# Two layer norms of a feed-forward stage change engines and share one root and one reciprocal

## The chip, the cores and the metric

The kernel runs on one core of a Trainium2 chip. The metric is the device time of one execution in microseconds, as the median of several runs; lower is better.

## What is computed

The network has 50,000 nodes and 12,500 edges with 128 features each. A first message-passing layer (L0) is followed by a graph transformer (L1) of three layers. The part that the change touches is the second half of each of those three layers, the feed-forward part:

```python
h = _layernorm(h + attn @ Wo[l] + bo[l], ln1_g[l], ln1_b[l])
ffn = jax.nn.relu(h @ W1[l] + b1[l]) @ W2[l] + b2[l]
h = _layernorm(h + ffn, ln2_g[l], ln2_b[l])
```

Here `_layernorm` subtracts the mean of a row's 128 features, divides by the square root of the variance plus 1e-5, multiplies by a gain and adds an offset. W1 is 128x256, W2 is 256x128. All data are 32-bit floats. After the third layer the result is added to the node features that came out of L0 (`x1_tab`).

## The kernel before

The nodes are cut into 98 tiles (NT) of 512 rows. A tile is an array of 128 partitions by 4 blocks of 128 features: each partition holds four rows, and row statistics run along the free dimension. The program goes through these stages: a sort of the edges, the message stage of L0, the update stage of L0, and then three times an attention stage (over 25 chunks of edges, with gathers and scatters by GpSimd) and a feed-forward stage over the 98 tiles.

Each engine has its own program. In the feed-forward stage each runs a function `step(i, s)` once per step of a software pipeline: `tile_at(i, s, lag)` gives the tile that is `lag` steps behind the newest one, and the blocks inside `step` are written in the order in which that engine executes them. A loop of four steps is the hardware loop's body. Engines agree through semaphores: `done(g)` is the count after tile g, `freed(g, depth)` the count that shows that a buffer of a ring of `depth` is free again. Nothing schedules the work but this written order.

For one tile the stage does the following. SyncE loads the rows (`n_in`) from `y_tab`. VectorE makes the row statistics (four BATCH_NORM_STATS2 in `stats`, line 1242, four BATCH_NORM_AGGREGATE in `mean_var`, line 1248). ScalarE takes the root (`std`, line 909), VectorE the reciprocal (`rstd`, line 1253) and the normalised rows `n_norm` (`normalise`, four TENSOR_SCALAR, line 1258, from SBUF to SBUF). TensorE transposes the four blocks (`turn`, line 745); ScalarE copies the result to `n_T` with gain and offset (line 1010). TensorE multiplies with W1 in two halves into PSUM banks 2 and 3, or 4 and 5 for odd tiles (line 843); ScalarE writes the two rectified halves `n_relu` (line 993). TensorE then adds, for each block, the transposed `n_T` and the two products with W2 in bank 6 or 7 (lines 854 to 856). VectorE makes the statistics of that bank, ScalarE the root, VectorE the reciprocal and the product minus mean times reciprocal (`shift`, a SCALAR_TENSOR_TENSOR of 128x4 from `n_mv` and `n_rs`, line 1265). ScalarE normalises from PSUM (`norm`, four ACTIVATE, line 915) into `n_norm2`. GpSimd multiplies by the gain (`n_scaled`, line 629) and adds the offset (line 637); in the last layer it adds the offset at line 633 and the rows of `x1_tab` of the tile before at line 645. SyncE stores the result, twice in the first two layers (`h_tab`, `y_tab`) and once to the output in the last.

The lags before: the second statistics stand six steps behind the first, GpSimd's work six (seven for line 645), the store nine and its landing ten.

Of the kernel before, what the change touches and what calls it, by code (L numbers as in the profile page):

```python
# [21 lines left out]
ALU = mybir.AluOpType  # L22
ACT = mybir.ActivationFunctionType
# [12 lines left out]
def build(nc, x, src, dst, edge_attr, W_msg, b_msg, W_upd, b_upd, gamma, beta, Wemb, Wq, bq, Wk, bk,  # L36
# [21 lines left out]
    with ctx:  # L58
# [92 lines left out]
        f = node | named("f", ["hidden", "relu", "ffn", "shifted"])  # L151
# [127 lines left out]
        n_sh3 = ring("n_sh3", [P, R])  # L279
        n_norm3 = [t[:, 0, :].rearrange("p (j f) -> p j f", j=R) for t in n_relu]  # L280
# [46 lines left out]
        def chunks(eng, step, ahead=0):  # L327
            steps(eng, EC, 6, step, 4, ahead)

# [9 lines left out]
        def _(sp):  # L339
# [94 lines left out]
            def layer(l, is_last):  # L434
# [11 lines left out]
                def step(i, s):  # L446
# [5 lines left out]
                    t = tile_at(i, s, 5)  # L452
# [4 lines left out]
                    t = tile_at(i, s, 9)  # L457
# [11 lines left out]
                    t = tile_at(i, s, 10)  # L469
# [3 lines left out]
                pipeline(sp, 11, step)  # L473
# [7 lines left out]
        def _(pool):  # L481
# [134 lines left out]
            def layer(l, is_last):  # L616
# [7 lines left out]
                def step(i, s):  # L624
                    t = tile_at(i, s, 6)
# [13 lines left out]
                    t = tile_at(i, s, 7)  # L639
# [7 lines left out]
                pipeline(pool, 10, step)  # L647
# [7 lines left out]
        def _(pe):  # L655
# [133 lines left out]
            for k in ("hidden", "ffn"):  # L789
                pe.sem_inc(f[k], NT + SEED)  # L790

            def layer(l, is_last):
# [40 lines left out]
                def step(i, s):  # L833
                    t = tile_at(i, s, 1)
                    if t:
                        turn(f, g0 + (4 * t[0] + t[1]), t[1], n_norm[t[1]])
                    t = tile_at(i, s, 2)
                    if t:
                        g, q = g0 + (4 * t[0] + t[1]), t[1]
                        pe.wait_ge(f["turned_copy"], done(g))  # L840
                        pe.wait_ge(f["relu"], freed(g, 2))
                        for k in range(2):
                            mm = pe.matmul(bank(2 + 2 * (q % 2) + k), w1[:, k * P:(k + 1) * P], n_T[q][:, :],  # L843
                                           start=True, stop=True)
                        mm.then_inc(f["hidden"], 1)
                    t = tile_at(i, s, 4)
                    if t:
# [3 lines left out]
                        pe.wait_ge(f["normed2"], freed(g, 2))  # L851
                        for j in range(R):
                            o, c = blocks(6 + q % 2)[:, j, :], slice(j * P, (j + 1) * P)
# [4 lines left out]
                pipeline(pe, 10, step)  # L858
# [7 lines left out]
        def _(act):  # L866
# [95 lines left out]
            def layer(l, is_last):  # L962
# [24 lines left out]
                def step(i, s):  # L987
                    t = tile_at(i, s, 3)
                    if t:
                        g, q = g0 + (4 * t[0] + t[1]), t[1]  # L990
                        act.wait_ge(f["hidden"], done(g))
                        for k in range(2):
                            ins = act.activation(n_relu[q][:, k, :], bank(2 + 2 * (q % 2) + k), ACT.Relu,  # L993
                                                 bias=folded[:, 3 + k:4 + k])
                        ins.then_inc(f["relu"], 1)
                    t = tile_at(i, s, 6)
                    if t:
                        g, q = g0 + (4 * t[0] + t[1]), t[1]
                        std(f, "2", g, q, n_mv2, n_sd2)
                        act.wait_ge(f["result"], freed(g, 4))  # L1000
                        norm(f, "2", g, blocks(6 + q % 2), n_norm2[q], n_sh2[q], n_rs2[q])
                    t = tile_at(i, s, 0)
                    if t:
                        std(f, "", g0 + (4 * t[0] + t[1]), t[1], n_mv, n_sd)
                    t = tile_at(i, s, 1)
# [6 lines left out]
                pipeline(act, 10, step)  # L1012
# [7 lines left out]
        def _(dve):  # L1020
# [313 lines left out]
            def layer(l, is_last):  # L1334
# [69 lines left out]
                def step(i, s):  # L1404
                    t0, t1, t6 = (tile_at(i, s, lag) for lag in (0, 1, 6))
# [48 lines left out]
```

## Time and profile before

| | |
|---|---|
| median of 3 runs | 4286.03 us (4283.62 to 4292.93) |
| span of the profiled execution | 4595.4 us |
| VectorE busy | 3351.4 us, 73% of the span |
| TensorE busy | 2923.0 us, 64% |
| GpSimd busy | 2627.7 us, 57% |
| ScalarE busy | 1855.9 us, 40% |
| mean granted clock of TensorE | 0.833 of full speed |

For the profiled execution no time is shown beside its span of 4595.4 us, so the span stands for it; it is 7% above the median of the runs without a profile. Durations of instructions are read from the profiled execution. Starts and durations are in microseconds from the span's beginning; a busy TensorE is not TensorE at its peak, since ends of matmuls are modelled. In the timeline several equal instructions in a row are merged into one row with their count.

### The profile page before, as it was taken

To read this page: it belongs to the slowest core of one execution; us is meant where nothing else is said; L and a number is where in the kernel's file an instruction comes from. 1 tells how busy PE (TensorE), PEld (TensorE's weight loads), DVE (VectorE), ACT (ScalarE), POOL (GpSimd) and SP (SyncE) were. 2 spreads that over 40 slices of the span, in tenths; PEclk is the share of its full clock that TensorE was granted. 3 is DMA by queue.
4 is the path that set the end of the run, shared out by engine and by line. 5 is a ranking of instruction groups with operands and counts; after the bars stand their busy time and mean duration, and the time that the engine had idled before them with its cause. 6 is when DMAs were issued, how large, how long until landed. Compare 5 with 4: busy or idle time off the path is not lost. (4 is left out here: it accounts for less than half of the span.)

```text
span 4595.4 us, 69031 instructions
## 1 busy us (share of the span) xinstructions
PE 2923.0 (64%) x13911; PEld 1966.3 (43%) x13911; DVE 3351.4 (73%) x12708; ACT 1855.9 (40%) x4331; POOL 2627.7 (57%) x2400
## 2 busy tenths in 40 slices
PE   6624444677775555488884545588885445577776
PEld 1203333455553333266663323366663223355554
DVE  8845565799995555589984555599994545699997
ACT  1201011577774111176673111267663111356655
POOL 3645555566665676444545766454455766466666
PEclk9965555899998766699997767699997677799999
DMA  6133332466663111144442111144442111244443
GB/s 232 55 111 85 90 90 65 157 213 213 216 214 129 38 41 42 43 142 148 146 151 92 37 42 40 48 148 151 148 146 81 39 39 44 67 126 130 127 126 111
DMA packets 283005, 501.44 MB, mean 109 GB/s; under 512 B 58180, under 2 KB 63540, under 8 KB 282644
## 3 DMA queue, kind: packets, MB, share of 16 engines
q1 hardware_dynamic: 241300, 426.94, 27.7%
q0 software_dynamic: 41600, 73.38, 6.0%
q8 instruction: 32, 0.52, 0.0%
q14 instruction: 73, 0.60, 0.0%
HBM read 248.09 MB, written 257.59 MB: 110 GB/s over the span
## 5 line engine op out<-in xcount | busy, mean ns | idle before, releaser
L915 ACT ACTIVATE n_norm<-ps,n_sh,n_rs 128x128 f32<-128x128 f32 x1568 | 589.2, 456 | 602.0 <-DVE n_sh L1265 599.3
L629 POOL TENSOR_TENSOR n_scaled<-n_norm,g_row 128x512 f32<-128x512 f32 x294 | 374.7, 1275 | 720.6 <-ACT n_norm L915 720.6
L1258 DVE TENSOR_SCALAR n_norm<-n_in,n_mv,n_rs 128x128 f32<-128x128 f32 x1176 | 699.7, 654 | 34.9
L843 PE MATMUL ps<-n_T,w 128*128 128x512 f32 x1176 | 558.5, 598 | 0.0
L551 POOL DMA_INDIRECT rows_a<-h_tab,idx_a x300 | 317.3, 1058 | 270.1 <-issue 178.3
L745 PE MATMUL ps<-ident,n_norm 128*128 128x128 f32 x1568 | 255.8, 287 | 330.9 <-DVE n_norm L1258 318.4
L855 PE MATMUL ps<-w,n_relu 128*128 128x128 f32 x2352 | 454.7, 275 | 0.0
L856 PE MATMUL ps<-w,n_relu 128*128 128x128 f32 x2352 | 454.7, 275 | 0.0
L562 POOL DMA_INDIRECT y_tab<-upd,idx_c x300 | 325.5, 1085 | 165.1 <-issue 90.6
L819 PE MATMUL ps<-e_aT,wk 128*128 128x512 f32 x150 | 124.8, 926 | 441.1 <-ACT e_bT L978 267.5
L855 PEld LDWEIGHTS ps<-w,n_relu 128*128 128x128 f32 x2352 | 355.4, 191 | 65.1 <-issue 59.6
L993 ACT ACTIVATE n_relu<-ps,folded 128x512 f32<-128x512 f32 x588 | 375.8, 704 | 13.8 <-PE ps L843 13.5
L1242 DVE BATCH_NORM_STATS2 n_bn<-ps 128x6 f32<-128x128 f32 x1568 | 341.5, 280 | 42.0 <-issue 19.0
L856 PEld LDWEIGHTS ps<-w,n_relu 128*128 128x128 f32 x2352 | 357.1, 192 | 0.0
L1248 DVE BATCH_NORM_AGGREGATE n_mv<-n_bn 128x2 f32<-128x6 f32 x3136 | 298.4, 156 | 68.7 <-DVE n_bn L1242 2.1
L551 POOL DMA_INDIRECT rows_b<-h_tab,idx_b x300 | 296.1, 987 | 91.4 <-issue 89.6
L745 PEld LDWEIGHTS ps<-ident,n_norm 128*128 128x128 f32 x1568 | 173.7, 143 | 390.7 <-issue 309.3
L854 PE MATMUL ps<-ident,n_T 128*128 128x128 f32 x1176 | 320.8, 273 | 6.7 <-ACT n_norm L915 6.7
L637 POOL TENSOR_TENSOR n_out<-n_scaled,b_row 128x512 f32<-128x512 f32 x196 | 264.5, 1350 | 65.6 <-POOL n_scaled L629 65.6
L1366 DVE SCALAR_TENSOR_TENSOR e_kq<-ps,folded,e_key 128x512 f32<-128x512 f32 x75 | 56.0, 747 | 310.8 <-ACT e_key L981 280.6
L909 ACT ACTIVATE n_sd<-n_mv,eps 128x4 f32<-128x4 f32 x784 | 245.3, 313 | 89.4 <-DVE n_mv L1248 87.3
L1242 DVE BATCH_NORM_STATS2 n_bn<-n_in 128x6 f32<-128x128 f32 x1176 | 247.0, 273 | 29.4 <-DMA n_in<-y_tab 29.4
(184 smaller groups left out, 6812.7 us busy)
## 6 DMA issues: line engine op xcount, KB each, us to landing
n_in<-y_tab SPq DMA_DIRECT2D x294, 256.0 KB, 2.7
h_tab<-n_out SPq DMA_DIRECT2D x196, 256.0 KB
y_tab<-n_out SPq DMA_DIRECT2D x196, 256.0 KB
n_in<-in_x SPq DMA_DIRECT2D x194, 256.0 KB
msg_tab<-b_upd_wide SPq DMA_DIRECT2D x98, 256.0 KB
n_add<-msg_tab SPq DMA_DIRECT2D x98, 256.0 KB, 2.7
x_tab<-n_out SPq DMA_DIRECT2D x98, 256.0 KB
h_tab<-n_h SPq DMA_DIRECT2D x98, 256.0 KB, 2.2
```

Of the source, the lines that this page charges most:

```text
L551: pool.indirect_dma_start(out=rows[q][:, j, :], out_offset=None, in_=t[:, :], in_offset=bass.IndirectOffsetOnAxis(ap=ix[q][:, j:j + 1], ax ...
L562: pool.indirect_dma_start(out=out_tab[:, :], out_offset=bass.IndirectOffsetOnAxis(ap=idx_c[q][:, j:j + 1], axis=0), in_=upd[q][:, j, :], i ...
L629: pool.tensor_tensor(out=n_scaled[q][:, :, :], in0=n_norm2[q][:, :, :], in1=wide(g2_row), op=ALU.mult).then_inc(f["scaled"], 1)
L745: tr = pe.transpose(blocks(q % 2)[:, j, :], rows[:, j, :], ident[:, :])
L843: mm = pe.matmul(bank(2 + 2 * (q % 2) + k), w1[:, k * P:(k + 1) * P], n_T[q][:, :], start=True, stop=True)
L854: pe.matmul(o, n_T[q][:, c], ident[:, :], start=True, stop=False, is_transpose=True)
L855: pe.matmul(o, n_relu[q][:, 0, c], w2[:, 0, :], start=False, stop=False)
L856: mm = pe.matmul(o, n_relu[q][:, 1, c], w2[:, 1, :], start=False, stop=True)
L915: ins = act.activation(out_rows[:, j, :], rows[:, j, :], ACT.Identity, bias=sh[:, j:j + 1], scale=rs[:, j:j + 1])
L993: ins = act.activation(n_relu[q][:, k, :], bank(2 + 2 * (q % 2) + k), ACT.Relu, bias=folded[:, 3 + k:4 + k])
L1242: ins = dve.bn_stats(bn[:, j, :], src_blocks[:, j, :])
L1258: ins = dve.tensor_scalar(normed[:, j, :], rows[:, j, :], mv[:, j, 0:1], rs[:, j:j + 1], ALU.subtract, ALU.mult)
```

## The change

All of it lies in the feed-forward stage of the three layers.

- VectorE no longer normalises the first time. It computes a short product (`f_sh`, SCALAR_TENSOR_TENSOR of 128x4), and ScalarE normalises from SBUF (`n_in` to `n_norm`, four ACTIVATE).
- ScalarE no longer normalises the second time. VectorE does it with four TENSOR_SCALAR from PSUM to SBUF (`n_norm2`); the second short product goes.
- One root on ScalarE and one reciprocal on VectorE serve the first norm of tile n and the second norm of tile n-6 at once: `f_mv`, `f_sd` and `f_rs` hold both as halves, 128x8 where there were two of 128x4 (function `batch`).
- The first layer's hidden halves lie in banks 2 and 3 alone, with a semaphore step for each half; the second product gets four banks (4 to 7) where it had two.
- The lags grow: transposes at 2, copy at 3, hidden product and rectifier at 4, second product at 5, second statistics at 6, second norm at 7, GpSimd at 8 and 9, store at 11, landing at 12. TensorE's written order becomes hidden product, second product, transposes.
- The load of a tile's rows now waits for ScalarE's first norm of the tile four before, as that is what reads `n_in` last.

```diff
+        def batch(i, s, lag):
+
+            b = item_at(i, s, lag, 4, NB)
+            if not b:
+                return None
+            first = not isinstance(b[0], int) or 4 * b[0] + b[1] < NT
+            second = not isinstance(b[0], int) or 4 * b[0] + b[1] >= 6
+            return 4 * b[0] + b[1], b[1], slice(0 if first else 1, 2 if second else 1), first, second
...
                 def step(i, s):
-                    t = tile_at(i, s, 1)
-                    if t:
-                        turn(f, g0 + (4 * t[0] + t[1]), t[1], n_norm[t[1]])
-                    t = tile_at(i, s, 2)
+                    t = tile_at(i, s, 4)
                     if t:
                         g, q = g0 + (4 * t[0] + t[1]), t[1]
                         pe.wait_ge(f["turned_copy"], done(g))
-                        pe.wait_ge(f["relu"], freed(g, 2))
+                        pe.wait_ge(f["relu"], freed(g, 1))
                         for k in range(2):
-                            mm = pe.matmul(bank(2 + 2 * (q % 2) + k), w1[:, k * P:(k + 1) * P], n_T[q][:, :],
-                                           start=True, stop=True)
-                        mm.then_inc(f["hidden"], 1)
-                    t = tile_at(i, s, 4)
+                            pe.matmul(bank(2 + k), w1[:, k * P:(k + 1) * P], n_T[q][:, :],
+                                      start=True, stop=True).then_inc(f["hidden"], 1)
+                    t = tile_at(i, s, 5)
...
+                    t = tile_at(i, s, 2)
+                    if t:
+                        turn(f, g0 + (4 * t[0] + t[1]), t[1], n_norm[t[1]])
...
                 def step(i, s):
+                    b = batch(i, s, 1)
+                    if b:
+                        n, q, part, first, second = b
+                        if first:
+                            act.wait_ge(f["mean_var"], done(g0 + n))
+                        if second:
+                            act.wait_ge(f["mean_var2"], done(g0 + n - 6))
+                        act.activation(f_sd[q][:, part, :], f_mv[q][:, part, :, 1], ACT.Sqrt, bias=eps[:, 0:1]
+                                       ).then_inc(f["stds"], 1)
...
+                    t = tile_at(i, s, 1)
+                    if t:
+                        g, q = g0 + (4 * t[0] + t[1]), t[1]
+                        act.wait_ge(f["shift1"], l * NT + (4 * t[0] + t[1]) + 1)
+                        act.wait_ge(f["turned"], freed(g, 4))
+                        for j in range(R):
+                            ins = act.activation(n_norm[q][:, j, :], n_in[q][:, j, :], ACT.Identity,
+                                                 bias=f_sh[q][:, j:j + 1], scale=f_rs[q][:, 0, j:j + 1])
+                        ins.then_inc(f["normed"], 1)
...
                     if t6:
                         g6, q6 = g0 + (4 * t6[0] + t6[1]), t6[1]
                         dve.wait_ge(f["ffn"], done(g6))
-                        stats(f, "2", g6, blocks(6 + q6 % 2), n_bn2[q6])
-                        mean_var(f, "2", g6, n_bn2[q6], n_mv2[q6])
+                        stats(f, "2", g6, blocks(4 + q6), n_bn2[q6])
+                    if b:
+                        n, qb, part, first, second = b
+                        dve.wait_ge(f["stds"], l * NB + n + 1)
+                        dve.reciprocal(f_rs[qb][:, part, :], f_sd[qb][:, part, :]).then_inc(f["rstds"], 1)
...
                     if t1:
-                        g1, q1 = g0 + (4 * t1[0] + t1[1]), t1[1]
-                        rstd(f, "", g1, q1, n_sd, n_rs)
-                        dve.wait_ge(f["rstd"], done(g1))
-                        normalise(f, g1, n_in[q1], n_norm[q1], n_mv[q1], n_rs[q1], 4)
+                        q1 = t1[1]
+                        dve.wait_ge(f["rstds"], l * NB + (4 * t1[0] + t1[1]) + 1)
+                        dve.scalar_tensor_tensor(f_sh[q1][:, :], f_mv[q1][:, 0, :, 0], -1.0, f_rs[q1][:, 0, :],
+                                                 ALU.mult, ALU.mult).then_inc(f["shift1"], 1)
                     if t6:
-                        rstd(f, "2", g6, q6, n_sd2, n_rs2)
-                        shift(f, "2", g6, n_mv2[q6], n_rs2[q6], n_sh2[q6])
+                        mean_var(f, "2", g6, n_bn2[q6], f_mv[(q6 + 6) % 4][:, 1, :, :])
+                    if t7:
+                        g7, q7 = g0 + (4 * t7[0] + t7[1]), t7[1]
+                        k7 = (q7 + 6) % 4
+                        dve.wait_ge(f["rstds"], l * NB + (4 * t7[0] + t7[1]) + 7)
+                        dve.wait_ge(f["result"], freed(g7, 4))
+                        for j in range(R):
+                            ins = dve.tensor_scalar(n_norm2[q7][:, j, :], blocks(4 + q7)[:, j, :],
+                                                    f_mv[k7][:, 1, j, 0:1], f_rs[k7][:, 1, j:j + 1],
+                                                    ALU.subtract, ALU.mult)
+                        ins.then_inc(f["normed2"], 1)
```

On VectorE, in the middle of the feed-forward stage, one step stood before like this (`BN_STATS` and `BN_AGGR` are the statistics; `ps` is PSUM):

```order
L1242 BN_STATS n_bn<-ps 128x6 x4
L1248 BN_AGGR n_mv<-n_bn 128x2 x4
L1242 BN_STATS n_bn<-n_in 128x6 x4
L1253 RECIPROCAL n_rs<-n_sd 128x4
L1258 TENSOR_SCALAR n_norm<-n_in,n_mv,n_rs 128x128 x4
L1253 RECIPROCAL n_rs<-n_sd 128x4
L1265 SCALAR_TENSOR_TENSOR n_sh<-n_mv,n_rs 128x4
L1248 BN_AGGR n_mv<-n_bn 128x2 x4
```

and stands now like this (a step of the changed kernel, with its own line numbers):

```order
L1264 BN_STATS n_bn<-ps 128x6 x4
L1435 REGISTER_ALU
L1436 RECIPROCAL f_rs<-f_sd 128x8
L1264 BN_STATS n_bn<-n_in 128x6 x4
L1444 SCALAR_TENSOR_TENSOR f_sh<-f_mv,f_rs 128x4
L1270 BN_AGGR f_mv<-n_bn 128x2 x4
L1452 REGISTER_ALU
L1454 TENSOR_SCALAR n_norm<-ps,f_mv,f_rs 128x128 x4
L347 REGISTER_ALU
L1270 BN_AGGR f_mv<-n_bn 128x2 x4
```

The four TENSOR_SCALAR read PSUM instead of `n_in`, one reciprocal of eight columns stands for two of four, and the short product now comes before the second aggregation and the norm, not at the end.

On ScalarE the same step stood before like this:

```order
L993 ACTIVATE n_relu<-ps,folded 128x512 x2
L909 ACTIVATE n_sd<-n_mv,eps 128x4
L915 ACTIVATE n_norm<-ps,n_sh,n_rs 128x128 x4
L908 REGISTER_ALU
L909 ACTIVATE n_sd<-n_mv,eps 128x4
L1010 ACTIVATE n_T<-ps,folded,layer_cols 128x512
```

and stands now like this:

```order
L1008 ACTIVATE f_sd<-f_mv,eps 128x8
L1013 REGISTER_ALU
L1015 ACTIVATE n_T<-ps,folded,layer_cols 128x512
L1021 ISA
L1022 ACTIVATE n_relu<-ps,folded 128x512
L1021 REGISTER_ALU
L1022 ACTIVATE n_relu<-ps,folded 128x512
L1028 REGISTER_ALU
L1029 REGISTER_ALU
L1031 ACTIVATE n_norm<-n_in,f_sh,f_rs 128x128 x4
```

The norm reads `n_in` in SBUF instead of PSUM and is the last work of the step; one root of the two is gone, and each rectified half has its own wait.

## Rows read from the trace of the kernel before

**Rows 1.** Stretch of layer 1: busy PE, PEld, DVE, ACT, POOL; clock; DMA share; GB/s.

```profile
2000.00:2440.00 440.00, 381.57 (x2326) 282.36 (x2325) 397.20 (x1910) 306.89 (x747) 218.73 (x167) 1.00 0.43 147
```

**Rows 2.** Groups by line, 2000 to 2440 us (layer 1) and 4050 to 4540 (layer 3).

```profile
L629 POOL TENSOR_TENSOR n_scaled<-n_norm,g_row 128x512 f32<-128x512 f32 x83 | 105.7, 1274 | 193.4 <-ACT n_norm L915 193.4
...
L629 POOL TENSOR_TENSOR n_scaled<-n_norm,g_row 128x512 f32<-128x512 f32 x80 | 102.0, 1275 | 176.6 <-ACT n_norm L915 176.6
```

**Rows 3.** Timeline, SyncE's queue: first loads of layers 1 and 3, first weight load after layer 1.

```profile
1934.84 24.46 SPq L451 DMA_DIRECT2D n_in<-y_tab  x10
...
2470.98 0.36 SPq L440 DMA_DIRECT2D wq<-in_L_gnn_Wq  x1
...
3970.05 1.75 SPq L451 DMA_DIRECT2D n_in<-y_tab  x4
```

**Rows 4.** Timeline, VectorE, one tile of layer 1 (start, length, engine, line, operation).

```profile
2208.23 0.86 DVE L1242 BATCH_NORM_STATS2 n_bn<-ps 128x6 f32<-128x128 f32 x4
...
2209.53 0.84 DVE L1242 BATCH_NORM_STATS2 n_bn<-n_in 128x6 f32<-128x128 f32 x4
...
2210.57 2.10 DVE L1258 TENSOR_SCALAR n_norm<-n_in,n_mv,n_rs 128x128 f32<-128x128 f32 x4
...
2212.80 0.16 DVE L1265 SCALAR_TENSOR_TENSOR n_sh<-n_mv,n_rs 128x4 f32<-128x4 f32 x1
2213.08 0.38 DVE L1248 BATCH_NORM_AGGREGATE n_mv<-n_bn 128x2 f32<-128x6 f32 x4
2213.38 0.86 DVE L1242 BATCH_NORM_STATS2 n_bn<-ps 128x6 f32<-128x128 f32 x4
```

**Rows 5.** Timeline, layer 3: GpSimd's operations of a step; VectorE's statistics, one norm block.

```profile
4204.61 1.27 POOL L629 TENSOR_TENSOR n_scaled<-n_norm,g_row 128x512 f32<-128x512 f32 x1 [2.40 <-ACT n_norm L915]
4206.07 1.29 POOL L633 TENSOR_TENSOR n_norm<-n_scaled,b_row 128x512 f32<-128x512 f32 x1 [0.18 <-POOL n_scaled L629]
4207.32 1.26 POOL L645 TENSOR_TENSOR n_out<-n_norm,n_add 128x512 f32<-128x512 f32 x1
...
4204.49 0.84 DVE L1242 BATCH_NORM_STATS2 n_bn<-n_in 128x6 f32<-128x128 f32 x4
...
4206.15 1.30 DVE L1258 TENSOR_SCALAR n_norm<-n_in,n_mv,n_rs 128x128 f32<-128x128 f32 x1
```

**Rows 6.** Timeline, update stage: the short product beside a GpSimd addition.

```profile
1308.84 1.22 DVE L1265 SCALAR_TENSOR_TENSOR n_sh<-n_mv,n_rs 128x4 f32<-128x4 f32 x1
...
1308.70 1.34 POOL L600 TENSOR_TENSOR n_scaled<-n_norm,beta_row 128x512 f32<-128x512 f32 x1 [0.34 <-POOL n_norm L596]
```

**Rows 7.** Timeline, TensorE, the same tile of layer 1.

```profile
2207.67 0.65 PE L745 MATMUL ps<-ident,n_norm 128*128 128x128 f32 x4 [0.53 <-DVE n_norm L1258]
2208.16 1.88 PE L843 MATMUL ps<-n_T,w 128*128 128x512 f32 x4
2209.87 0.27 PE L854 MATMUL ps<-ident,n_T 128*128 128x128 f32 x1
...
2210.43 0.27 PE L854 MATMUL ps<-ident,n_T 128*128 128x128 f32 x1
```

**Rows 8.** Timeline, message stage: VectorE reads blocks from PSUM; then the next group.

```profile
353.23 1.12 DVE L1234 SCALAR_TENSOR_TENSOR upd<-ps,e_rc,b_upd_row 128x128 f32<-128x128 f32 x4
354.27 0.86 DVE L1181 BATCH_NORM_STATS2 n_bn<-n_in 128x6 f32<-128x128 f32 x4
```

**Rows 9.** Timeline, start of layer 1: norm blocks from SBUF while GpSimd is idle.

```profile
1939.76 1.12 DVE L1258 TENSOR_SCALAR n_norm<-n_in,n_mv,n_rs 128x128 f32<-128x128 f32 x4
```

**Rows 10.** Timeline, GpSimd in layer 1: the second addition and its idle time.

```profile
2195.14 1.39 POOL L637 TENSOR_TENSOR n_out<-n_scaled,b_row 128x512 f32<-128x512 f32 x1 [0.34 <-POOL n_scaled L629]
```

**Rows 11.** Line 915, ScalarE: duration in ns, least, median, most; from PSUM, from SBUF.

```profile
L915 ACT ACTIVATE n_norm<-ps,n_sh,n_rs x1568: 447/457/465, 838.8 to 4580.1; 128x128 f32<-128x128 f32 x196
L915 ACT ACTIVATE n_relu<-n_out,n_sh,n_rs x196: 479/517/539, 857.7 to 1441.3; 128x128 f32<-128x128 f32 x196
```

**Rows 12.** DMA issues by line: size, microseconds to landing.

```profile
n_in<-y_tab SPq DMA_DIRECT2D x294, 256.0 KB, 2.7
```

More of the change, by code:

```diff
@@ L472, in step @@
                         sp.sem_inc(f["stored"], 1)
-                pipeline(sp, 11, step)
+                pipeline(sp, 13, step)
             with sp.Fori(0, L - 1) as l:
@@ L646, in step @@
                                            in1=n_add[q][:, :, :], op=ALU.add).then_inc(f["result"], 1)
-                pipeline(pool, 10, step)
+                pipeline(pool, 13, step)
             with pool.Fori(0, L - 1) as l:
@@ L788, in _ @@
             pe.sem_inc(a["score"], EC + SEED)
-            for k in ("hidden", "ffn"):
-                pe.sem_inc(f[k], NT + SEED)
+            pe.sem_inc(f["ffn"], NT + SEED)
             def layer(l, is_last):
@@ L857, in step @@
                         mm.then_inc(f["ffn"], 1)
-                pipeline(pe, 10, step)
+                    t = tile_at(i, s, 2)
+                    if t:
+                        turn(f, g0 + (4 * t[0] + t[1]), t[1], n_norm[t[1]])
+                pipeline(pe, 13, step)
             with pe.Fori(0, L - 1) as l:
@@ L987, in step @@
                 def step(i, s):
-                    t = tile_at(i, s, 3)
[L989 to L1005, printed above, removed]
+                    b = batch(i, s, 1)
[7 more added lines that the diff above has]
+                                       ).then_inc(f["stds"], 1)
+                    t = tile_at(i, s, 3)
                     if t:
@@ L1011, in step @@
                                        scale=layer_cols[:, VG1:VG1 + 1]).then_inc(f["turned_copy"], 1)
-                pipeline(act, 10, step)
+                    t = tile_at(i, s, 4)
+                    if t:
+                        n, g, q = 4 * t[0] + t[1], g0 + (4 * t[0] + t[1]), t[1]
+                        for k in range(2):
+                            act.wait_ge(f["hidden"], 2 * (l * NT + n) + (k + 1))
+                            ins = act.activation(n_relu[q][:, k, :], bank(2 + k), ACT.Relu,
+                                                 bias=folded[:, 3 + k:4 + k])
+                        ins.then_inc(f["relu"], 1)
+                    t = tile_at(i, s, 1)
+                    if t:
+                        g, q = g0 + (4 * t[0] + t[1]), t[1]
[5 more added lines that the diff above has]
+                        ins.then_inc(f["normed"], 1)
+                pipeline(act, 13, step)
             with act.Fori(0, L - 1) as l:
@@ L1404, in step @@
                 def step(i, s):
-                    t0, t1, t6 = (tile_at(i, s, lag) for lag in (0, 1, 6))
+                    t0, t1, t6, t7 = (tile_at(i, s, lag) for lag in (0, 1, 6, 7))
+                    b = batch(i, s, 1)
                     if t6:
```

25 lines of the change are left out of this document (15 added, 10 removed).

## The prediction

> **What bounds the kernel now.** I read the busy time by stretch first, then the groups by line, then the timelines of the engines in one tile, and last the places where a row is much longer than its neighbours of the same kind.
>
> In layer 1's feed-forward stage VectorE is busy 397 of 440 us, TensorE 382, ScalarE 307 and GpSimd 219, at full granted clock [rows 1]. In these 440 us 83 tiles pass, in 490 us of layer 3 80 [rows 2]: 5.30 and 6.13 us per tile. Layer 1's stage lasts 2470.98 - 1934.84 = 536.1 us, layer 3's from 3970.05 to the span's end, 625.4 us [rows 3]. So 98 tiles make 519.5 and 600.3 us, and 16.6 and 25.1 us are filling and draining. Layer 2 is layer 1's copy in the program and is counted like it.
>
> VectorE is the busiest engine, but not all of that is work. Its four norm blocks take 2.10 us in a tile of layer 1 [rows 4], while the same four take 1.12 us where GpSimd is idle [rows 9]. The timeline of layer 3 shows why: a block that starts at 4206.15 in GpSimd's addition (4206.07 to 4207.36) ends at 4207.45, 1.30 us long [rows 5]. It is held until the addition ends, and then gets in although GpSimd's next addition is booked from 4207.32. Statistics beside an addition are not lengthened: four take 0.84 us in the first one [rows 5], as they do in [rows 4]. So the norm from SBUF to SBUF is what VectorE and GpSimd fight over, and layer 3, with three additions instead of two, pays more.
>
> Below VectorE lies TensorE: transposes 0.49 us, hidden product 1.71, second product four times 0.56, together 4.44 us per tile by the starts [rows 7]. That is the floor under anything that the change can give.
>
> **What the change does to a tile.** (1) VectorE loses the four norm blocks from SBUF and one reciprocal; it gets four blocks from PSUM and a reciprocal of eight columns. No row shows TENSOR_SCALAR of a 128x128 block from PSUM. The nearest reads PSUM with a column factor too and takes 354.27 - 353.23 = 1.04 us for four, 1.12 to the end of the last [rows 8], just what the old blocks take undisturbed [rows 9]. The bounds are 0.20 us a block (statistics from PSUM, 0.86 us for four, [rows 4]) and 0.34, one block's whole length in [rows 8] with no overlap. I take 0.26, as that row has the nearest operands. The Trainium skill, VectorE: DVE Perf Modes, section "The TRN2 errata — SBUF-src ops pay a fixed extra latency per instruction", speaks against the swap: it gives an fp32 operation 120 fixed cycles from PSUM against 58 from SBUF and half the speed, by my estimate 131 ns more a block. The rows show no such step, 1.12 us for four blocks either way; by the rule the sum below would be 154 us smaller and the time 4173.
>
> (2) The short product stays on VectorE but stands elsewhere. It is a SCALAR_TENSOR_TENSOR with two inputs in SBUF, and this kind is held too: 1.22 us for four columns, ending at 1310.06 where GpSimd's addition ends at 1310.04 [rows 6]. Before, it came when GpSimd was idle, 0.16 us [rows 4]. Now GpSimd begins when VectorE's second norm ends, and the short product comes about 2 us after that (aggregation 0.30, second statistics 0.80, reciprocal 0.16, first statistics 0.77). That is inside GpSimd's second addition. So a new wait takes the old one's place, and it closes a loop: short product, aggregation, second norm, GpSimd's additions, short product. Its length is a tile's time. Layers 1 and 2: release 0.02 [rows 6], to the aggregation 0.12, aggregation 0.30 [rows 4], norm 1.12 [rows 8], handing over 0.18, addition 1.27, gap 0.34 [rows 5, 10], second addition 1.27 (the 1.39 in that row holds the wait for a norm block): **4.62 us**. Layer 3: the gap is 0.18 and the second addition 1.29 [rows 5], and I let the short product in before the third as in that row: **4.49 us**. Queued behind the held product stand the second aggregation, the norm and, through it, GpSimd; ScalarE's first norm waits for it as well. Without any hold VectorE's own work would be about 3.7 us.
>
> (3) ScalarE loses one root of 0.3 us, and its norm reads SBUF at 517 ns a block instead of 457 [rows 11], 0.24 us more a tile. It was busy 307 us for 83 tiles, 3.7 each [rows 1]; it stays there, and the 4.49 us above cover it.
>
> (4) TensorE does the same work in another order. The single pair of hidden banks makes the next hidden product wait for ScalarE's rectifying: 1.71 us of product and 1.14 for two halves, even one after the other, are under 3.1. Four banks for the second product only loosen a wait. Free while the tile takes 4.49; without that cover this chain would still be below TensorE's floor.
>
> (5) SyncE issues the same transfers. A load now waits for ScalarE's norm of four tiles before and stands behind stores that lag two steps more; both come due some two steps, 9 us, before VectorE reads, and the landing takes 2.7 us [rows 12]. I cost it at nothing; it would count if those 9 us went below 2.7.
>
> (6) Two more steps of draining per layer: between 0 and two tiles' times of 4.6; I take 6 us, as a draining step has less to do.
>
> **The sum.** Layers 1 and 2: 98 x 4.62 + 16.6 + 6 = 475.4 instead of 536.1, 60.7 us saved in each. Layer 3: 98 x 4.49 + 25.1 + 6 = 471.1 instead of 625.4, 154.3 us. Together 276 us of the span of 4595.4. That execution stands 7% above the median of 4286.03, and no row says where; I scale the saving by 4286/4595 = 0.933 to 257 us: **4030 us**. Unscaled it would be 4010.
>
> **The rivals.**
> - *The short product slips through* and TensorE sets the pace at 4.44 in all layers. For it: VectorE could reach it in the gap between two additions. Against: that needs it 0.2 us earlier each time, and TensorE's own pace would place it inside the addition. Saved 2 x 78.4 + 159.2 = 316 us, scaled 295: 3991. Chance 0.12.
> - *The norm from PSUM is dearer*, 0.34 a block: 0.32 us a tile, 94 us of the saving, 4117. For it: the different source. Chance 0.15.
> - *A second hold in layer 3.* If the PSUM norm is held as well, it waits out the third addition, 0.84 us a tile, 82 us: 4105. If the short product itself loses its place to the third addition, 1.26 us, 123 us: 4144. The Trainium skill, SBUF — State Buffer, section "SBUF: two separate sides", says that only VectorE operations in a two-port mode or with two SBUF inputs wait for GpSimd. No row here shows a norm from PSUM beside an addition. Against: the block that got in between [rows 5]. Chance 0.08.
> - *The change moves the wait and no more*: loads or stores become the pace near 5.3 us. Nothing in the rows asks for it. 4286, chance 0.04.
> - *Slower.* Place: VectorE's second norm. If in every layer one of its four blocks is held for an addition as in [rows 5], 1.30 instead of 0.26, the loop grows by 1.04 us, 306 us over 294 tiles, 30 more than saved: 4314. It decides from 0.94 us a tile on. Against: in the loop above both additions of layers 1 and 2 are over when the norm runs. Chance, with like mishaps, 0.06.
>
> **How the numbers follow.** My forecast has 0.55. The range goes from the TensorE floor, unscaled (3970), to just above the second hold in layer 3 (4150); outside lie no change, slower, and the dearest PSUM norm. A measurement of this kernel tells 0.2%, some 9 us, from no change. Faster than that 0.90, within it 0.04, slower 0.06.
>
> **What would show it.** In the new profile: the tile's time 4.6 us in layers 1 and 2 and 4.5 in layer 3; the first norm on ScalarE near 0.5 us a block; PSUM norm blocks at 0.26 us spacing and none over 0.4; the short product with a mean near 1 us, ending with GpSimd's second addition; TensorE idle below 0.3 us a tile. It is wrong if the PSUM blocks are long, if layer 3 keeps more than 5 us a tile, or if VectorE waits for ScalarE's root.

## The result, and the profile after

The changed kernel takes 3965.97 us, median of 4 runs (3964.12 to 3968.18). The kernel before, beside it on the same chip, takes 4288.05 (4283.62 to 4292.93). The ratio is 0.9249, 95% interval 0.9238 to 0.9259: 322 us faster, where 257 were forecast, and 4 us below the low end of the range.

The two stretches of 320 us inside layer 1's and layer 3's feed-forward stages, in the columns of [rows 1], from the changed kernel:

```profile
1820.00:2140.00 320.00, 320.00 (x2050) 246.59 (x2049) 302.09 (x1611) 286.56 (x586) 186.41 (x146) 1.00 0.54 180
3580.00:3900.00 320.00, 320.00 (x2019) 243.97 (x2018) 320.00 (x1575) 270.44 (x574) 270.44 (x215) 1.00 0.59 177
```

TensorE, which idled 58 of 440 us in [rows 1], is now busy throughout both. In layer 3 VectorE is too, so busy time alone doesn't say which of the two sets the pace.

SyncE's queue in the changed kernel shows where the stages begin and end, as in [rows 3]:

```profile
1748.87 1.29 SPq L466 DMA_DIRECT2D n_in<-y_tab  x3
2203.32 0.36 SPq L455 DMA_DIRECT2D wq<-in_L_gnn_Wq  x1
2621.94 1.29 SPq L466 DMA_DIRECT2D n_in<-y_tab  x3
3076.26 0.34 SPq L455 DMA_DIRECT2D wq<-in_L_gnn_Wq  x1
3492.50 1.75 SPq L466 DMA_DIRECT2D n_in<-y_tab  x4
```

Layers 1 and 2 last 454.4 and 454.3 us; layer 3, to the span's end at 3962.4, 469.9. The forecast, before it was scaled, had 475.4, 475.4 and 471.1. So layer 3 came out as worked out, and layers 1 and 2 came out 21 us better each.

Groups by line in the changed kernel, with the columns of [rows 2]: the first four from 1820 to 2140 us (layer 1), the last two from 3580 to 3900 us (layer 3):

```profile
L1031 ACT ACTIVATE n_norm<-n_in,f_sh,f_rs 128x128 f32<-128x128 f32 x294 | 120.6, 482 | 1.6 <-DVE f_sh L1444 0.8
...
L1454 DVE TENSOR_SCALAR n_norm<-ps,f_mv,f_rs 128x128 f32<-128x128 f32 x294 | 97.7, 390 | 0.0
...
L644 POOL TENSOR_TENSOR n_scaled<-n_norm,g_row 128x512 f32<-128x512 f32 x73 | 92.8, 1271 | 108.4 <-DVE n_norm L1454 108.4
...
L1444 DVE SCALAR_TENSOR_TENSOR f_sh<-f_mv,f_rs 128x4 f32<-128x4 f32 x73 | 50.1, 686 | 0.0
...
L644 POOL TENSOR_TENSOR n_scaled<-n_norm,g_row 128x512 f32<-128x512 f32 x71 | 90.4, 1273 | 36.5 <-DVE n_norm L1454 36.5
...
L1444 DVE SCALAR_TENSOR_TENSOR f_sh<-f_mv,f_rs 128x4 f32<-128x4 f32 x72 | 79.1, 1098 | 0.0
```

Line 644 gives the pace: 320/73 = 4.38 us per tile in layer 1; layer 3 has 71 or 72 tiles in the window, 4.47 by the starts below, where before had 5.30 and 6.13 [rows 2]. The short product, 0.16 us before [rows 4], has a mean of 686 ns in layer 1 and 1098 in layer 3: it is held, as forecast, but in layer 1 not always. The timeline of layer 1 shows both cases. VectorE, some of its rows over two tiles:

```profile
1999.77 1.03 DVE L1454 TENSOR_SCALAR n_norm<-ps,f_mv,f_rs 128x128 f32<-128x128 f32 x3
...
2002.70 1.18 DVE L1444 SCALAR_TENSOR_TENSOR f_sh<-f_mv,f_rs 128x4 f32<-128x4 f32 x1
2003.80 0.37 DVE L1270 BATCH_NORM_AGGREGATE f_mv<-n_bn 128x2 f32<-128x6 f32 x4
2004.09 1.33 DVE L1454 TENSOR_SCALAR n_norm<-ps,f_mv,f_rs 128x128 f32<-128x128 f32 x4
...
2007.25 0.14 DVE L1444 SCALAR_TENSOR_TENSOR f_sh<-f_mv,f_rs 128x4 f32<-128x4 f32 x1
...
2009.81 0.30 DVE L1264 BATCH_NORM_STATS2 n_bn<-ps 128x6 f32<-128x128 f32 x1 [0.60 <-PE ps L866]
```

GpSimd in the same stretch (first operation, then the addition that it is followed by):

```profile
2000.99 1.27 POOL L644 TENSOR_TENSOR n_scaled<-n_norm,g_row 128x512 f32<-128x512 f32 x1 [1.74 <-DVE n_norm L1454]
2002.59 1.27 POOL L652 TENSOR_TENSOR n_out<-n_scaled,b_row 128x512 f32<-128x512 f32 x1 [0.34 <-POOL n_scaled L644]
2005.60 1.27 POOL L644 TENSOR_TENSOR n_scaled<-n_norm,g_row 128x512 f32<-128x512 f32 x1 [1.74 <-DVE n_norm L1454]
2007.21 1.32 POOL L652 TENSOR_TENSOR n_out<-n_scaled,b_row 128x512 f32<-128x512 f32 x1 [0.34 <-POOL n_scaled L644]
2009.11 1.27 POOL L644 TENSOR_TENSOR n_scaled<-n_norm,g_row 128x512 f32<-128x512 f32 x1 [0.58 <-DVE n_norm L1454]
```

The product at 2002.70 comes 0.11 us into the second operation and ends with it (2003.88 against 2003.86). That tile takes 2005.60 - 2000.99 = 4.61 us, the loop of the prediction. The next product, at 2007.25, gets in at the boundary: it takes 0.14, the second operation is 1.32 long instead of 1.27, and the tile takes 3.51. In the middle of layer 1's stage (60 us off at each end) the product is held in 60 of 77 tiles: 60 at 4.61 and 17 at 3.51 make a mean of 4.37, TensorE's pace. All 17 that slip through start 1.82 or 1.83 us after the end of the norm before; four that start there are held, and so is every later one. So an early start is needed and doesn't decide alone: in layer 2 17 slip and 8 that start there are held, and in a second profile of the changed kernel (told with the last experiment) 18 slip and 24 are held in layer 1.

Layer 3, VectorE and below it GpSimd:

```profile
3700.71 1.10 DVE L1444 SCALAR_TENSOR_TENSOR f_sh<-f_mv,f_rs 128x4 f32<-128x4 f32 x1
...
3702.02 1.33 DVE L1454 TENSOR_SCALAR n_norm<-ps,f_mv,f_rs 128x128 f32<-128x128 f32 x4
```

```profile
3700.52 1.27 POOL L648 TENSOR_TENSOR n_norm<-n_scaled,b_row 128x512 f32<-128x512 f32 x1 [0.18 <-POOL n_scaled L644]
3701.75 1.27 POOL L660 TENSOR_TENSOR n_out<-n_norm,n_add 128x512 f32<-128x512 f32 x1
...
3704.99 1.27 POOL L648 TENSOR_TENSOR n_norm<-n_scaled,b_row 128x512 f32<-128x512 f32 x1 [0.18 <-POOL n_scaled L644]
```

The product ends with the second operation (3701.81 against 3701.79) and gets in before the third, though that one is booked from 3701.75. The norm from PSUM starts at 3702.02, inside the third operation (3701.75 to 3703.02), and its first three blocks run beside it; the four take 1.33 us, the same as in layer 1 at 2004.09, where GpSimd is idle: it is not held. The Trainium skill, SBUF — State Buffer, section "SBUF: two separate sides", has VectorE and GpSimd exclude each other only where VectorE's operation runs in a two-port mode or has two SBUF inputs. The trace agrees on both kinds: the product with two SBUF inputs is held (in 79 of 79 tiles in the middle of layer 3's stage, with a length of 1.1 us instead of 0.14), the norm from PSUM is not.

### The profile page after: what moved, and what is told of

It is laid out like the page before. It is cut to its first block, busy times and chain, and to the rows that moved or that the text cites. A ratio compares the mean times of both kernels' runs of the same rounds, so it can differ in the third digit from the quotient of the medians.

```text
span 3962.4 us, 69406 instructions
## 1 busy us (share of the span) xinstructions
PE 2888.3 (73%) x13911; PEld 1978.0 (50%) x13911; DVE 3113.5 (79%) x12432; ACT 1908.0 (48%) x4055; POOL 2591.6 (65%) x2400
## 4 chain that ended last, share of the span: by engine, by line
PE 38%; POOL 25%; issue 19%; DVE 11%; DMA 3%; ACT 2%; POOLq 1%; DVEq 0%; SPq 0%; ACTq 0%
PE ps L854 13%; POOL rows_b L566 9%; POOL y_tab L577 7%; PE ps L866 7%; PE ps L865 7%; POOL rows_a L566 6%; PE ps L760 3%; PE ps L864 3%; DVE n_bn L1264 2%; DVE n_norm L1280 2%; PE ps L765 2%; POOL msg_tab L577 2%; PE ps L767 2%; DVE n_sh L1287 2%; ACT n_norm L928 2%
## 5 line engine op out<-in xcount | busy, mean ns | idle before, releaser
L1031 ACT ACTIVATE n_norm<-n_in,f_sh,f_rs 128x128 f32<-128x128 f32 x1176 | 482.8, 482 | 57.8 <-DVE f_sh L1444 54.3
L1022 ACT ACTIVATE n_relu<-ps,folded 128x512 f32<-128x512 f32 x588 | 393.1, 684 | 49.4 <-PE ps L854 40.0
L1454 DVE TENSOR_SCALAR n_norm<-ps,f_mv,f_rs 128x128 f32<-128x128 f32 x1176 | 391.0, 390 | 0.1
L566 POOL DMA_INDIRECT rows_a<-h_tab,idx_a x300 | 296.1, 987 | 143.9 <-issue 82.3
L760 PE MATMUL ps<-ident,n_norm 128*128 128x128 f32 x1568 | 241.3, 277 | 86.0 <-ACT n_norm L1031 63.7
L827 PE MATMUL ps<-ident,rows_a 128*128 128x128 f32 x300 | 77.5, 409 | 300.2 <-DMA rows_b<-h_tab,idx_b 300.2
L652 POOL TENSOR_TENSOR n_out<-n_scaled,b_row 128x512 f32<-128x512 f32 x196 | 251.1, 1281 | 65.1 <-POOL n_scaled L644 63.5
L854 PEld LDWEIGHTS ps<-n_T,w 128*128 128x128 f32 x1176 | 202.2, 192 | 147.5 <-issue 144.8
L611 POOL TENSOR_TENSOR n_norm<-n_norm,gamma_row 128x512 f32<-128x512 f32 x98 | 126.4, 1290 | 199.8 <-ACT n_norm L928 199.8
L1416 DVE RECIPROCAL e_rinv<-e_rden 128x512 f32<-128x512 f32 x75 | 251.5, 3353 | 2.6
```

The lines of the kernel that those rows point to most:

```text
L566: pool.indirect_dma_start(out=rows[q][:, j, :], out_offset=None, in_=t[:, :], in_offset=bass.IndirectOffsetOnAxis(ap=ix[q][:, j:j + 1], ax ...
L760: tr = pe.transpose(blocks(q % 2)[:, j, :], rows[:, j, :], ident[:, :])
L854: pe.matmul(bank(2 + k), w1[:, k * P:(k + 1) * P], n_T[q][:, :], start=True, stop=True).then_inc(f["hidden"], 1)
L1022: ins = act.activation(n_relu[q][:, k, :], bank(2 + k), ACT.Relu, bias=folded[:, 3 + k:4 + k])
L1031: ins = act.activation(n_norm[q][:, j, :], n_in[q][:, j, :], ACT.Identity, bias=f_sh[q][:, j:j + 1], scale=f_rs[q][:, 0, j:j + 1])
L1454: ins = dve.tensor_scalar(n_norm2[q7][:, j, :], blocks(4 + q7)[:, j, :], f_mv[k7][:, 1, j, 0:1], f_rs[k7][:, 1, j:j + 1], ALU.subtract, AL ...
```

## The experiments

**The kernel before, profiled again.** The profiled execution of before stood 7% above the median, and the prediction scaled its sum by that. Where do those 309 us lie?

> The kernel before, unchanged, for a second profile. Theory: the 309 us by which the first profile's span (4595.4) exceeded the median lay in the stages with gathers alone (message stage 508 us, attention 485, 485, 478), and the feed-forward stages are as long in undisturbed runs as in that profile. Then this span is near 4285 us, the message stage near 390, attention near 418, and the feed-forward stages 536, 536 and 625 us. Rival: the excess was spread over the span in proportion, as the prediction's factor 0.933 assumed; then the feed-forward stages are near 500, 500 and 583 us.

This execution took 4290.1 us, its span 4288.4. SyncE's queue:

```profile
1754.35 0.82 SPq L451 DMA_DIRECT2D n_in<-y_tab  x2
...
2290.80 0.36 SPq L440 DMA_DIRECT2D wq<-in_L_gnn_Wq  x1
...
3663.01 1.28 SPq L451 DMA_DIRECT2D n_in<-y_tab  x3
```

Layer 1's feed-forward stage lasts 536.4 us, layer 3's 625.3: to 0.3 us what [rows 3] show. The stage of the messages, which gathers rows, takes 391.4 instead of 508.0, the three attention stages 421.0, 420.3 and 416.2 instead of 485.5, 484.8 and 477.9. Together that is 307 us, the whole difference of the two spans (4595.4 and 4288.4). The first execution was longer in the stages that gather and nowhere else, and the feed-forward saving counts one to one. What disturbed them no row shows.

**The lags, the banks and the shared root, norms on their old engines.** Edit to the changed kernel (VectorE gets the old norm at lag 1 and the product at lag 7):

```diff
-                    t = tile_at(i, s, 1)
+                    t = tile_at(i, s, 7)
...
-                            ins = act.activation(n_norm[q][:, j, :], n_in[q][:, j, :], ACT.Identity,
-                                                 bias=f_sh[q][:, j:j + 1], scale=f_rs[q][:, 0, j:j + 1])
+                            ins = act.activation(n_norm2[q][:, j, :], blocks(4 + q)[:, j, :], ACT.Identity,
+                                                 bias=f_sh[q][:, j:j + 1], scale=f_rs[(q + 6) % 4][:, 1, j:j + 1])
...
```

> The changed kernel with the wider lags, the new banks, TensorE's new order and the shared root and reciprocal, but the two norms back on their old engines: VectorE normalises the first time from SBUF, ScalarE the second from PSUM. Theory (the gain comes from taking the SBUF norm off VectorE, where GpSimd's additions hold it): little gain, 4200 to 4300 us, tiles near 5.1 us in layers 1 and 2 and 6 us in layer 3, norm blocks with a mean of 0.6 us or more. Rival (the lags and banks give the gain): 3970 to 4050 us.

Measured: 4278.08 us, 0.9962 (0.9946 to 0.9978). The stages take 528.8, 528.2 and 623.5 us, 7.6, 7.6 and 1.8 less than before. VectorE in layer 1:

```profile
2103.83 2.18 DVE L1446 TENSOR_SCALAR n_norm<-n_in,f_mv,f_rs 128x128 f32<-128x128 f32 x4
...
2109.11 2.12 DVE L1446 TENSOR_SCALAR n_norm<-n_in,f_mv,f_rs 128x128 f32<-128x128 f32 x4
```

The four blocks take 2.12 to 2.18 us, as in [rows 4]. As long as VectorE's norm reads SBUF, the hold stays, and the rest of the change is worth 0.4%.

**The swap alone**, on the kernel before with its lags, banks and two roots:

```diff
-                        act.wait_ge(f["result"], freed(g, 4))
-                        norm(f, "2", g, blocks(6 + q % 2), n_norm2[q], n_sh2[q], n_rs2[q])
+                    t = tile_at(i, s, 1)
+                    if t:
+                        g, q = g0 + (4 * t[0] + t[1]), t[1]
+                        act.wait_ge(f["shift2"], done(g))
...
+                            ins = act.activation(n_norm[q][:, j, :], n_in[q][:, j, :], ACT.Identity,
+                                                 bias=n_sh2[q][:, j:j + 1], scale=n_rs[q][:, j:j + 1])
...
```

> The kernel before with only the two norms swapped: old lags, old banks, two roots and two reciprocals. Theory (the swap gives the gain): 3990 to 4110 us, tiles of 4.4 to 4.9 us; what is left against the changed kernel is waiting from step to step, since ScalarE's norm, the transposes and the copy now follow one another in one step. Rival (the lags and banks give the gain): above 4200 us.

Measured: 4317.28 us, 1.0043 (1.0027 to 1.0059). I had looked for 3990 to 4110, so this missed. Stages: 570.2, 569.6, 577.7. Layer 3 gains 48 us and layers 1 and 2 lose 34 each; every layer takes 5.50 to 5.52 us a tile. ScalarE in layer 1, and below it TensorE:

```profile
2101.49 1.26 ACT L993 ACTIVATE n_relu<-ps,folded 128x512 f32<-128x512 f32 x2 [0.94 <-PE ps L843]
...
2102.83 1.64 ACT L1006 ACTIVATE n_norm<-n_in,n_sh,n_rs 128x128 f32<-128x128 f32 x4
...
2107.00 1.27 ACT L993 ACTIVATE n_relu<-ps,folded 128x512 f32<-128x512 f32 x2 [0.94 <-PE ps L843]
...
2108.35 1.64 ACT L1006 ACTIVATE n_norm<-n_in,n_sh,n_rs 128x128 f32<-128x128 f32 x4
```

```profile
2104.60 0.65 PE L745 MATMUL ps<-ident,n_norm 128*128 128x128 f32 x4 [0.92 <-ACT n_norm L1006]
2105.08 1.88 PE L843 MATMUL ps<-n_T,w 128*128 128x512 f32 x4
```

These rows close a loop through two engines: ScalarE's norm (2102.83 to 2104.47), 0.13 to the transposes at 2104.60, the hidden product queued behind them (2105.08 to 2106.96), 0.04 to the rectifying at 2107.00, 1.35 to the norm of the next tile at 2108.35: 5.52 us. In the old lags the transposes and the norm that feeds them stand in one step, and TensorE's written order puts the hidden product, which doesn't need that norm, behind them. With the norm on VectorE the same order cost 0.53 us of TensorE's time [rows 7]; with ScalarE, which also rectifies, it closes.

**The swap with the new banks**, the old lags and order kept (edit on the kernel just told):

```diff
-                        pe.wait_ge(f["relu"], freed(g, 2))
+                        pe.wait_ge(f["relu"], freed(g, 1))
...
-                            o, c = blocks(6 + q % 2)[:, j, :], slice(j * P, (j + 1) * P)
+                            o, c = blocks(4 + q)[:, j, :], slice(j * P, (j + 1) * P)
...
```

> The kernel before with the two norms swapped and with the changed kernel's banks (one pair for the hidden halves, four for the second product), but with the old lags, TensorE's old order and two roots. Theory (both banks and lags are needed to take a chain out of the single step): the banks free TensorE's second product from VectorE's norm, but ScalarE's norm, transposes, copy and the root that follows VectorE's statistics still run within one step, so a tile takes 4.6 to 5.3 us: 4010 to 4230 us. Rival (the banks alone were what the swap lacked): near the changed kernel, 3966 to 4000 us. Other rival (only the lags matter): no faster than the run with the swap alone, 4300 us.

Measured: 4307.0 us, 1.0046 (1.0028 to 1.0064); stages 570.2, 570.0, 576.4, so the 4010 to 4230 that I had looked for was missed too. The new banks alone mend nothing: TensorE waits 0.9 us for ScalarE's norm in each of 81 tiles in the middle of layer 1, as it did with the old ones. By elimination, what opens the loop is what the change has besides: the lags, with the new written order on TensorE and ScalarE and the semaphore step for each hidden half. The shared root is told apart from these further down; these three are not told apart from each other.

**Two banks instead of four for the second product**, all else as changed:

```diff
-                        pe.wait_ge(f["normed2"], freed(g, 4))
+                        pe.wait_ge(f["normed2"], freed(g, 2))
...
-                            o, c = blocks(4 + q)[:, j, :], slice(j * P, (j + 1) * P)
+                            o, c = blocks(4 + q % 2)[:, j, :], slice(j * P, (j + 1) * P)
...
```

VectorE's statistics and second norm read the same two banks.

> The changed kernel with two PSUM banks for the second product, as before, instead of four; all else as changed. Theory (lags and banks are worth something only together with the swap, by keeping one step's chain from closing within the step): TensorE's second product then waits for VectorE's norm of two tiles before, which runs in the same step, so tiles grow to 4.6 to 5.2 us: 4010 to 4200 us. Rival (the banks are needless): 3966 us within 10.

Measured: 4394.61 us, 1.0251 (1.0232 to 1.027), slower than before and beyond the 4010 to 4200 that I had looked for. VectorE, and below it TensorE, in layer 1:

```profile
2100.57 0.89 DVE L1264 BATCH_NORM_STATS2 n_bn<-ps 128x6 f32<-128x128 f32 x4 [2.25 <-PE ps L866]
...
2102.57 1.33 DVE L1454 TENSOR_SCALAR n_norm<-ps,f_mv,f_rs 128x128 f32<-128x128 f32 x4
...
2106.44 0.89 DVE L1264 BATCH_NORM_STATS2 n_bn<-ps 128x6 f32<-128x128 f32 x4 [2.25 <-PE ps L866]
```

```profile
2103.96 0.33 PE L864 MATMUL ps<-ident,n_T 128*128 128x128 f32 x1 [1.27 <-DVE n_norm L1454]
```

The second product of tile n needs the bank that VectorE frees with the norm of tile n-2; that norm stands behind the statistics of tile n-1, and those wait for the product of n-1. So the two engines take turns: 5.87 us for this tile (2100.57 to 2106.44), 5.89 in the mean of layer 1. The prediction called the four banks a wait merely loosened; they are worth some 430 us.

**A root and a reciprocal for each half again**, all else as changed:

```diff
-                        act.activation(f_sd[q][:, part, :], f_mv[q][:, part, :, 1], ACT.Sqrt, bias=eps[:, 0:1]
-                                       ).then_inc(f["stds"], 1)
+                        for h in range(part.start, part.stop):
+                            ins = act.activation(f_sd[q][:, h, :], f_mv[q][:, h, :, 1], ACT.Sqrt, bias=eps[:, 0:1])
+                        ins.then_inc(f["stds"], 1)
...
-                        dve.reciprocal(f_rs[qb][:, part, :], f_sd[qb][:, part, :]).then_inc(f["rstds"], 1)
+                        for h in range(part.start, part.stop):
+                            ins = dve.reciprocal(f_rs[qb][:, h, :], f_sd[qb][:, h, :])
+                        ins.then_inc(f["rstds"], 1)
```

> The changed kernel, but with two roots of 128x4 and two reciprocals of 128x4 per step in place of one of 128x8 each. Theory (TensorE paces layers 1 and 2, and ScalarE and VectorE have room): 0.2 us more of ScalarE and 0.1 us more of VectorE per tile are covered in layers 1 and 2; in layer 3 they lie outside the loop of short product, norm and additions; 3966 to 3985 us. Rival (the saved root and reciprocal are much of the gain): 0.3 us a tile over 294 tiles, 4050 us or more.

Measured: 4014.68 us, 0.9348 (0.9333 to 0.9364), by the ratios 42 us more than with one root, and outside the 3966 to 3985 that I had looked for. Stages 472.6, 473.1, 469.9: layers 1 and 2 pay 18 and 19 us, layer 3 nothing; the 5 us left over are not placed. VectorE and GpSimd in layer 1:

```profile
2043.39 1.21 DVE L1447 SCALAR_TENSOR_TENSOR f_sh<-f_mv,f_rs 128x4 f32<-128x4 f32 x1
...
2048.03 1.20 DVE L1447 SCALAR_TENSOR_TENSOR f_sh<-f_mv,f_rs 128x4 f32<-128x4 f32 x1
```

```profile
2043.30 1.28 POOL L652 TENSOR_TENSOR n_out<-n_scaled,b_row 128x512 f32<-128x512 f32 x1 [0.34 <-POOL n_scaled L644]
...
2047.93 1.27 POOL L652 TENSOR_TENSOR n_out<-n_scaled,b_row 128x512 f32<-128x512 f32 x1 [0.34 <-POOL n_scaled L644]
```

Now the product never starts earlier than 1.88 us after the norm, against 1.82 where it could slip. It is held in all 77 tiles of layer 1, and a tile takes 4.62 us: the very loop that the prediction had for layers 1 and 2.

**The short product ahead of the first statistics**, one group moved on VectorE:

```diff
-                    if t0:
-                        g0_, q0 = g0 + (4 * t0[0] + t0[1]), t0[1]
-                        dve.wait_ge(n_loaded[q0], 16 * (l * uses(q0, NT, 4) + t0[0] + 1))
-                        stats(f, "", g0_, n_in[q0], n_bn[q0])
                     if t1:
...
+                    if t0:
+                        g0_, q0 = g0 + (4 * t0[0] + t0[1]), t0[1]
...
```

> The changed kernel with one group moved on VectorE: the short product (and its wait) before the four first statistics instead of behind them. Theory (the product is held behind GpSimd's second addition, and this hold paces layer 3): it now comes 0.75 us earlier, falls into the first addition, is let in at that addition's end, and the statistics follow; the loop is no longer the pace, layer 3 goes from 4.47 to TensorE's 4.37 us a tile, layers 1 and 2 stay at 4.37: 3956 us, 10 less than the changed kernel. Rival (the hold costs nothing, since TensorE is the pace in layer 3 too): the same 3966 us.

Measured: 3958.09 us (3954.36 to 3964.7), 0.9229 (0.9217 to 0.9242). VectorE in layer 3:

```profile
3700.30 1.05 DVE L1440 SCALAR_TENSOR_TENSOR f_sh<-f_mv,f_rs 128x4 f32<-128x4 f32 x1
...
3704.86 0.27 DVE L1440 SCALAR_TENSOR_TENSOR f_sh<-f_mv,f_rs 128x4 f32<-128x4 f32 x1
...
3709.06 0.16 DVE L1440 SCALAR_TENSOR_TENSOR f_sh<-f_mv,f_rs 128x4 f32<-128x4 f32 x1
```

These three tiles are one turn of a cycle that repeats: one product is held by the second operation for some 1 us, one only 0.1 us by the first, one not at all. The long hold falls on 25 of 76 tiles of layer 1 and 26 of 78 of layer 3, and all three layers run at 4.38 us: TensorE's pace. Layer 3's stage falls from 469.9 to 461.4.

**Both of these together**: two roots, and the product first.

> Two roots and two reciprocals per step, as in the run with two roots, and the short product before the first statistics. Theory (the second reciprocal cost 18 us in each of layers 1 and 2 only because it made the short product miss the gap between GpSimd's two additions, so that it was held in every tile): with the product inside the first addition that is gone, tiles of 4.37 us in all layers, 3955 to 3970 us. Rival (the second root and reciprocal cost their own time): tiles stay at 4.62 us in layers 1 and 2, 4010 us.

Measured: 3957.2 us, 0.9231 (0.9214 to 0.9248), 4.38 us a tile in all layers. A second root and reciprocal cost nothing by themselves. What they cost in the run with two roots was that they made the product late.

**Less work for TensorE.** The residual's transposing matmuls of the second product are left out, four a tile:

```diff
-                            pe.matmul(o, n_T[q][:, c], ident[:, :], start=True, stop=False, is_transpose=True)
-                            pe.matmul(o, n_relu[q][:, 0, c], w2[:, 0, :], start=False, stop=False)
+                            pe.matmul(o, n_relu[q][:, 0, c], w2[:, 0, :], start=True, stop=False)
```

> The changed kernel without the four transposing matmuls that add the residual in the second product: it leaves the residual of the second norm out, to take 0.44 us a tile from TensorE (4.37 to 3.93) and nothing from the others. Theory (TensorE paces layers 1 and 2, the loop of short product and additions layer 3): layers 1 and 2 fall to 4.0 to 4.3 us a tile, layer 3 stays at 4.47: 3890 to 3945 us. Rival (VectorE and GpSimd pace all three layers): 3966 us within 10.

Measured: 3895.8 us, 0.9088 (0.9071 to 0.9104). Layers 1 and 2 fall to 417.0 and 421.2 us (3.96 and 4.04 a tile), layer 3 stays at 468.0 (4.46). Layer 1's stage on SyncE's queue:

```profile
1753.05 1.29 SPq L466 DMA_DIRECT2D n_in<-y_tab  x3
...
2170.05 0.36 SPq L455 DMA_DIRECT2D wq<-in_L_gnn_Wq  x1
```

So TensorE set the pace of layers 1 and 2, and the loop through the held product that of layer 3. In layers 1 and 2 the product now paces too: VectorE waits for TensorE 0.9 us in 280 us of layer 1, where it waited 17.3 in 320, and 44 of 75 products slip through, 31 are held, which at 3.51 and 4.61 makes the 3.96. Of the products that start at 1.82 or 1.83 us 16 are held in this run.

**The best version again, beside the changed kernel again.**

> The changed kernel, unchanged, beside the next run on the same chip: 3966 us, layer 3 at 4.47 us a tile.

> The changed kernel with the short product before the first statistics, a second time, to set it against the changed kernel on one chip. Theory (the hold paces layer 3): 6 to 12 us faster than the changed kernel beside it. Rival: no difference above 4 us.

Measured on one chip, 5 runs each: changed 3970.47 us (3966.7 to 3972.96), 0.9261 (0.9249 to 0.9274); with the product first 3953.74 (3951.38 to 3958.88), 0.9221 (0.9208 to 0.9233). The runs don't overlap, so the moved product gives a gain of its own. By the medians it is some 17 us, 0.4%, and above the 6 to 12 that I had looked for. The two profiled executions stand only 8 us apart, with 8.2 us gained in layer 3's stage, 3.2 in layers 1 and 2 and some 3 lost in other stages. So 11 us can be placed in the stages that the edit touches, as the expectation had it, and the rest can't.

## Why the prediction was wrong in size

**What held.** The hold of VectorE's SBUF norm behind GpSimd was what the change removed: with it the lags gave 0.4% and no more. The short product took its place in the hold. In layer 3 that closes the loop at 4.47 us, where 4.49 was worked out (its terms add up to 4.48), and the stage lasts 469.9 where the sum had 471.1. ScalarE's norm cost 482 ns a block, not 517 [rows 11], and ScalarE's whole tile 3.9 us in layer 1 (286.56 for 73 tiles) instead of 3.7, under cover either way. The two further steps of draining, taken at 6 us, measured 9.6 in layer 1 (454.4 - 98 x 4.369 = 26.2 against 16.6) and 7 in layer 3.

**Failed: the scaling by 0.933.** "That execution stands 7% above the median of 4286.03, and no row says where; I scale the saving by 4286/4595 = 0.933". The excess lay in the gather stages, and the stages that the change touches were the same to 0.5 us. Unscaled the sum gave 276 us and 4010; the scaling took 19 us off it without a reason.

**Failed: the 4.62 us in every tile of layers 1 and 2.** The loop exists (4.61 in the held tiles, 4.62 throughout with two roots), but the product slipped into the gap in 17 of 77 tiles. The step that failed is where the product falls: "about 2 us" after the norm, from parts that add up to 2.03, put it inside the second addition every time; at its earliest it came 1.82 us after the norm, at that addition's start. The rival named that and was given 0.12; its objection, that TensorE's own pace would place the product inside the addition, missed what held tiles do to the next one. Each held tile takes 0.24 us more than TensorE's; after three or four of them VectorE no longer waits for TensorE before its PSUM statistics, so the product comes at its earliest, 1.82 us after the norm, and 17 of the 21 that start there slip; after a slip VectorE waits for TensorE again (0.60 us at 2009.81), and the next product is late. So the mean settles at TensorE's pace, 4.37 instead of 4.62: 0.251 x 98 = 24.6 us a layer, less 3.6 of longer draining, 21.0. With the 19 us above, twice 21 and the 1 us of layer 3 make 62 of the 64 us that the forecast was too high. That the phases settle so is my reading of the timeline; that a delay of 0.06 us in the product ends the slipping and brings 4.62 is shown by the run with two roots, and that TensorE's pace was what limited the slips is shown by the run with less work for TensorE, where 44 of 75 slip and the tile takes 3.96.

**Right by two errors: the length of the loop.** The PSUM norm took 1.33 us for four, not 1.12, but from the end of the product to the norm 0.21 us passed (3701.81 to 3702.02), not the 0.42 taken for release to aggregation and aggregation; in layer 1 it is 0.21 too (2003.88 to 2004.09). They cancel. By the estimate that the prediction made from the Trainium skill, VectorE: DVE Perf Modes, section "The TRN2 errata — SBUF-src ops pay a fixed extra latency per instruction", a block from PSUM would be 131 ns dearer; measured it is (1.33 - 1.12)/4 = 53 ns against [rows 9]. The rule had the sign, and the size more than twice too large. The rows of before hid it: [rows 8] show another operation, and it is a poor stand-in.

**Wrong in weight: the lags and the banks**, costed at nothing and "only loosen a wait". By themselves, with the shared root, they gain 0.4%, but without them the swap is worth nothing: 5.52 us a tile in the old lags, 5.89 with two banks. Forecasting the whole, this did no harm; it would have for anyone who took the swap alone. My slower rival, a PSUM norm held for an addition, had the wrong place, as line 1454 of the changed kernel shows (duration in ns, least, median, most):

```profile
L1454 DVE TENSOR_SCALAR n_norm<-ps,f_mv,f_rs x1176: 367/395/409, 1775.3 to 3943.7; 128x128 f32<-128x128 f32 x196
```

None of 1176 blocks is over 409 ns, so none was held.

**The range** ended at 3970 because that was the TensorE floor at 4.44 a tile [rows 7]; the floor measured 4.37 to 4.38 (transposes 0.44 instead of 0.49 apart from the hidden product, in the new order).

## What to carry to other kernels

When an operation is moved out of a place where another engine holds it up, ask which small operation moves in: a product of four columns, held for about 1 us, set the pace of layer 3 here, and one group moved ahead of another took it off the pace again. Before a saving is scaled to the median, find the stage in which the profiled execution differs; a stage that is the same in both counts in full. Swapping two operations between engines is also a change of loops: write down who waits for whom within one step, and give each wait a step of lag or a bank of its own.

## What the runs showed of the hardware that I had not expected

- A short VectorE operation with two SBUF inputs gets in between two GpSimd operations, even those booked back to back (layer 3, 3701.79), and is held to the end of one if it comes 0.1 us after the start. In layer 1, 1.82 us after the norm it could slip and at 1.88 never, and the difference was 0.25 us a tile; at 1.82 it was held as well, in 4 of 21 tiles here and in 24 of 42 in the second profile.
- The same kernel's profile can be 307 us longer with its feed-forward stages equal to 0.5 us: what stretched touched only the stages that gather.
